# First node stage of a graph kernel moved beside the ranking of edge list 1, with its statistics and copies on ScalarE

## The diff under test

The first node stage becomes a function of its own on ScalarE and TensorE, placed ahead of the dealing of list 1. ScalarE takes the sums and the sums of squares of the rows of x by its accumulators, normalizes each tile, and makes every copy out of PSUM, those of the embeddings too; TensorE adds the bias by a matmul of one row; VectorE only inverts the deviations and adds two bias vectors, between the scan and the counts of `list_1`. The tiles go one by one through a chain with a turn of lag between its steps. x is loaded in five chunks, ahead of the cleared slots; the six weights of this stage have a semaphore of their own. Keys and values go through two staging buffers of five tiles into `kv_tab`. The scattered columns go from 112 to 96, so the dealing has 38 steps for 36.

```diff
-    SCATTERED = 112
+    SCATTERED = 96
...
+        past = column
+        staged = [region_b[0:NP, NT * J1 // 2:NT * J1 // 2 + CH * 2 * D], staged_x[0:NP, :]]
...
         @block.sync
             load_list(0, src, dst)
+            for c in range(NCH):
+                for lo, hi in HALVES:
+                    sp.dma_start(X[lo:hi, c * CH:(c + 1) * CH, :], node(x)[lo:hi, c * CH:(c + 1) * CH, :]).then_inc(s_back[c], 16)
             sp.wait_ge(s_empty, 1)
             sp.dma_start(slot_tab.rearrange("(p t) d -> p t d", p=128), slots_).then_inc(s_cleared, 16)
-            for lo, hi in HALVES:
-                sp.dma_start(X[lo:hi, :, :], node(x)[lo:hi, :, :]).then_inc(s_x, 16)
...
+                if l == 0:
+                    for c in range(NCH):
+                        sp.wait_ge(NS[0]["projc"], (c + 1) * CH)
+                        for lo, hi in HALVES:
+                            sp.dma_start(node(kv_tab)[lo:hi, c * CH:(c + 1) * CH, :], staged[c % 2][lo:hi, :, :]).then_inc(NS[0]["tab"], 16)
+                        sp.wait_ge(NS[0]["tab"], LANDED * (c + 1))
+                        sp.sem_inc(NS[0]["kvst"], 1)
...
                 if l == 0:
+                    sp.wait_ge(D_[0]["all"], 1)
                     load_list(1, ffn_edges[1, :], ffn_edges[0, :])
...
         @block.scalar
+            def first_node_stage():
+                s = NS[0]
+                for c in range(NCH):
+                    act.wait_ge(s_back[c], LANDED)
+                    for t in range(c * CH, (c + 1) * CH):
+                        nc.scalar.activation(junk[:, t % CH, :], X[:, t, :], ACT.Identity, scale=-1.0 / DM, accum_out=minus_mean[:, t:t + 1]).then_inc(s["means"], 1)
+                    act.wait_ge(s["means"], (2 * c + 1) * CH)
+                    for t in range(c * CH, (c + 1) * CH):
+                        nc.scalar.activation(junk[:, CH + t % CH, :], X[:, t, :], ACT.Square, bias=minus_mean[:, t:t + 1], accum_out=squares[:, t:t + 1]).then_inc(s["means"], 1)
+                act.wait_ge(s["means"], 2 * NT)
+                act.wait_ge(s_const, 1)
+                nc.scalar.activation(std[:, :], squares[:, :], ACT.Sqrt, scale=1.0 / DM, bias=eps[:, 0:1]).then_inc(s["std"], 1)
+                act.wait_ge(s["stats"], 1)
+                for k in range(NT + 4):
+                    if k < NT:
+                        if k >= 3:
+                            act.wait_ge(s["xT"], k - 2)
+                        nc.scalar.activation(xn0[:, k % 3, :], X[:, k, :], ACT.Identity, scale=std[:, k:k + 1], bias=minus_shift[:, k:k + 1]).then_inc(s["norm"], 1)
+                    t = k - 1
+                    if 0 <= t < NT:
+                        act.wait_ge(s["xT"], t + 1)
+                        if t >= 2:
+                            act.wait_ge(s["emb"], t - 1)
+                        nc.scalar.copy(xnT0[:, t % 2, :, :], bank(t % 2)[:, 0:2 * NP].rearrange("p (a n) -> p a n", a=2)).then_inc(s["xTc"], 1)
+                    t = k - 2
+                    if 0 <= t < NT:
+                        act.wait_ge(s["emb"], t + 1)
+                        nc.scalar.copy(EMB[:, t, :], bank(2)[0:NP, 0:D]).then_inc(s["embc"], 1)
+                    t = k - 3
+                    if 0 <= t < NT:
+                        act.wait_ge(s["eT"], t + 1)
+                        if t >= 2:
+                            act.wait_ge(s["proj"], t - 1)
+                        nc.scalar.copy(eT0[:, t % 2, :], bank(3)[:, 0:NP]).then_inc(s["eTc"], 1)
+                    t = k - 4
+                    if t >= 0:
+                        act.wait_ge(s["proj"], t + 1)
+                        if t % CH == 0 and t >= 2 * CH:
+                            act.wait_ge(s["kvst"], t // CH - 1)
+                        nc.scalar.copy(Q[:, t, :], bank(4 + t % 2)[0:NP, 0:D])
+                        nc.scalar.copy(staged[t // CH % 2][:, t % CH, :], bank(4 + t % 2)[0:NP, D:3 * D]).then_inc(s["projc"], 1)
...
+            first_node_stage()
             for step in range(STEPS1):
...
         @block.tensor
+            def first_node_stage():
+                s = NS[0]
+                for k in range(NT + 3):
+                    if k < NT:
+                        pe.wait_ge(s["norm"], k + 1)
+                        if k >= 2:
+                            pe.wait_ge(s["xTc"], k - 1)
+                        for a in range(2):
+                            last = nc.tensor.transpose(bank(k % 2)[:, a * NP:(a + 1) * NP], xn0[:, k % 3, a * 128:(a + 1) * 128], ident[0:NP, 0:NP])
+                        last.then_inc(s["xT"], 1)
+                    t = k - 1
+                    if 0 <= t < NT:
+                        pe.wait_ge(s["xTc"], t + 1)
+                        if t >= 1:
+                            pe.wait_ge(s["embc"], t)
+                        for a in range(2):
+                            nc.tensor.matmul(bank(2)[0:NP, 0:D], xnT0[:, t % 2, a, :], wP[:, a, :], start=(a == 0), stop=False)
+                        nc.tensor.matmul(bank(2)[0:NP, 0:D], ones[0:1, 0:NP], bP[0:1, :], start=False, stop=True).then_inc(s["emb"], 1)
+                    t = k - 2
+                    if 0 <= t < NT:
+                        pe.wait_ge(s["embc"], t + 1)
+                        if t >= 1:
+                            pe.wait_ge(s["eTc"], t)
+                        nc.tensor.transpose(bank(3)[:, 0:NP], EMB[:, t, :], ident[0:NP, 0:NP]).then_inc(s["eT"], 1)
+                    t = k - 3
+                    if t >= 0:
+                        pe.wait_ge(s["eTc"], t + 1)
+                        if t >= 2:
+                            pe.wait_ge(s["projc"], t - 1)
+                        nc.tensor.matmul(bank(4 + t % 2)[0:NP, 0:3 * D], eT0[:, t % 2, :], wqkv[:, 0, :], start=True, stop=True).then_inc(s["proj"], 1)
+                    if k == 0:
+                        count_tiles(0)
+                    if k == 1:
+                        count_past(0)
+                pe.wait_ge(s["xTc"], NT)
...
+            pe.wait_ge(s_w_first, 16 * N_FIRST)
             count_edges(0)
-            count_tiles(0)
-            count_past(0)
+            first_node_stage()
...
         @block.vector
             def list_1():
...
                 own.did(v.tensor_tensor_scan(cnt_p, hot_p, hot_p, 0.0, ALU.add, ALU.max))
-                own.wait()
+                dve.wait_ge(NS[0]["std"], 1)
+                own.did(v.reciprocal(std[:, :], std[:, :]))
+                dve.wait_ge(s_w_first, 16 * N_FIRST)
+                own.did(v.tensor_tensor(bP[:, :], bP[:, :], bPos[:, :], ALU.add))
+                own.wait()
+                v.tensor_tensor(minus_shift[:, :], minus_mean[:, :], std[:, :], ALU.mult).then_inc(NS[0]["stats"], 1)
...
             for l in range(2):
-                node_stage(l)
                 if l == 0:
                     add_scattered()
+                else:
+                    node_stage(l)
```

More of the change, by code:

```diff
@@ L127, in parts @@
                 at += n
-        part_of, kt, pay, pos, tcol, key1, pay1, column, past = parts(
-            region_c, J1, J1, J1, J1, J1, J1, J1, T1, T1)
+        part_of, kt, pay, pos, tcol, key1, pay1, column, staged_x, xn0, xnT0, eT0 = parts(
+            region_x[:, NT * DM:], J1, J1, J1, J1, J1, J1, J1, T1, CH * 2 * D, 3 * DM, 2 * 2 * NP, 2 * NP)
+        past = column
+        staged = [region_b[0:NP, NT * J1 // 2:NT * J1 // 2 + CH * 2 * D], staged_x[0:NP, :]]
+        staged = [a.rearrange("p (k d) -> p k d", k=CH) for a in staged]
+        xn0 = xn0[0:NP, :].rearrange("p (r d) -> p r d", r=3)
+        xnT0 = xnT0.rearrange("p (r a n) -> p r a n", r=2, a=2)
+        eT0 = eT0.rearrange("p (r n) -> p r n", r=2)
         column_i = column.bitcast(i32)
@@ L190, in graph_block_kernel @@
         rden = rden.rearrange("p (t h) -> p t h", t=NT)
+        minus_mean, squares, minus_shift = sb("minus_mean", [NP, NT]), sb("squares", [NP, NT]), sb("minus_shift", [NP, NT])
+        eps = sb("eps", [NP, 1])
         hot = [region_b[0:P1, 0:NT * J1 // 2].bitcast(f16), hot2[0:P2, :].bitcast(f16)]
@@ L212, in graph_block_kernel @@
         hn = sb("hn", [NP, NT, DG])
+        junk = region_c[0:NP, 0:2 * CH * DM].rearrange("p (k d) -> p k d", k=2 * CH)
         adm = sb("adm", [NP, NT, 2, HG])
@@ L259, in graph_block_kernel @@
         bank16 = lambda i: PS[:, i, :].bitcast(bf16)
-        total = [bank(4)[0:NT, 0:1], bank(6)[0:NT, 40:41]]
-        up_to = [bank(5)[0:NT, 0:1], bank(6)[0:NT, 41:42]]
+        total = bank(6)[0:NT, 40:41]
+        up_to = bank(6)[0:NT, 41:42]
         bases = [bank(6)[0:P1, 0:NT], bank(6)[0:P2, 0:NT]]
@@ L269, in graph_block_kernel @@
         s_lists, s_x, s_w, s_w12 = sem("s_lists"), sem("s_x"), sem("s_w"), sem("s_w12")
+        s_w_first = sem("s_w_first")
         s_iota, s_x_tab = sem("s_iota"), sem("s_x_tab")
@@ L280, in graph_block_kernel @@
         node_sems = ("var", "std", "emb_at", "e5", "eT", "eTc", "proj", "projc", "own")
-        NS = [{k: sem(f"s_{k}{i}") for k in node_sems + of_stage}
```

(76 more changed lines are left out.)

## What the kernel has to compute

```python
def _layernorm(x, axis=-1, eps=1e-05):
    m = jnp.mean(x, axis=axis, keepdims=True)
    v = jnp.var(x, axis=axis, keepdims=True)
    return (x - m) / jnp.sqrt(v + eps)

def _L0_gnn_ref(x, edge_index, W_P_w, W_P_b, W_pos, q1, k1, v1, ...):
    z = x @ W_P_w + W_P_b
    embeds = z + W_pos                       # 3125 x 128
    embeds = gt_layer(edge_index, embeds, q1, k1, v1, ln1_s, ln1_b)
    ...
# gt_layer: q = embeds[rows] @ qT, k = embeds[cols] @ kT, v = embeds[cols] @ vT,
# attention per edge with 8 heads, sums over the edges of each node, layer norm

x = x + _L0_gnn_ref(_layernorm(x), edge_index, ...)
x = x + _L0_ffn_ref(_layernorm(x)[None], ...)[0]
```

## The kernel as it stood

| what | value |
|---|---|
| time, median of 3 runs | 2212.41 us (2212.24 to 2214.39) |
| profiled execution, its own time | 2213.55 us |
| its span | 2211.7 us |
| VectorE busy | 1726.6 us (78%) |
| TensorE busy | 1475.5 us (67%) |
| GpSimd busy | 1299.2 us (59%) |
| ScalarE busy | 811.9 us (37%) |

### One profiled run, no edit

One profiled execution on the slowest core, in us unless ns is written; L12 is line 12 of the kernel. 1 busy time (PEld: TensorE's weight loads), 2 busy tenths in 40 slices (PEclk: granted clock), 3 DMA queues, 4 the chain that ended last, 5 costly groups with the idle time before them and its releaser, 6 DMA issues. The chain is left out here.

```text
span 2211.7 us, 35009 instructions
## 1 busy us (share of the span) xinstructions
PE 1475.5 (67%) x9210; PEld 1268.7 (57%) x9211; DVE 1726.6 (78%) x4167; ACT 811.9 (37%) x2282; POOL 1299.2 (59%) x1232
## 2 busy tenths in 40 slices
PE   0596755666656564576676666772799988888860
PEld 0353545656555563266665566661598888886760
DVE  8998347777777876588887888877479999997678
ACT  0696421111111111433333333331366677663320
POOL 0588547777777773177777777760067777770000
PEclk9998778776877875778888887776589999998555
DMA  4000223333333333233333333343111211226213
GB/s 95 1 2 2 44 87 101 100 98 100 100 98 100 99 100 41 74 99 102 100 101 101 99 99 101 99 84 108 35 29 36 45 36 36 45 36 169 58 43 109
DMA packets 71194, 166.59 MB, mean 75 GB/s; under 512 B 24865, under 2 KB 34067, under 8 KB 70782
## 3 DMA queue, kind: packets, MB, share of 16 engines
q0 software_dynamic: 52560, 112.66, 20.5%
q1 hardware_dynamic: 17702, 48.89, 7.9%
q10 hardware_dynamic: 770, 3.20, 0.4%
HBM read 138.15 MB, written 26.39 MB: 74 GB/s over the span
## 5 line engine op out<-in xcount | busy, mean ns | idle before, releaser
L439 POOL DMA_INDIRECT region_k<-kv_tab,idx x832 | 851.7, 1024 | 368.7 <-issue 214.8
L747 PE MATMUL PS<-ident,region_x 128*125 128x128 bf16 x848 | 112.9, 268 | 397.8 <-DVE region_x L1236 397.7
L455 POOL DMA_INDIRECT region_c<-gate_tab,idx x280 | 290.0, 1036 | 85.3 <-issue 70.1
L747 PEld LDWEIGHTS PS<-ident,region_x 128*125 128x125 bf16 x848 | 82.0, 165 | 447.3 <-DVE region_x L1236 446.8
L781 PE MATMUL PS<-region_c,region_v 125*128 x1680 | 316.9, 349 | 0.5 <-ACT region_v L554 0.5
L756 PE MATMUL PS<-region_v,region_x 128*125 128x136 f32 x1664 | 314.5, 349 | 0.0
L1281 DVE TENSOR_TENSOR region_a<-PS,region_k 128x512 f32<-128x512 f32 x208 | 143.6, 690 | 217.4 <-DMA region_k<-kv_tab,idx 134.1
L756 PEld LDWEIGHTS PS<-region_v,region_x 128*125 128x125 f32 x1664 | 296.4, 257 | 0.0
L563 ACT ACTIVATE region_v<-att 128x32 f32<-128x32 f32 x208 | 47.7, 229 | 643.4 <-DVE att L1289 643.4
L781 PEld LDWEIGHTS PS<-region_c,region_v 125*128 125x128 f32 x1680 | 280.2, 251 | 0.8 <-issue 0.8
L1254 DVE TENSOR_TENSOR region_x<-PS,region_x 125x136 f32 x832 | 242.2, 291 | 20.5 <-PE PS L756 7.6
(11 more groups left out here) (247 smaller groups left out, 2480.9 us busy)
## 6 DMA issues: line engine op xcount, KB each, us to landing
region_k<-kv_tab,idx POOLq DMA_INDIRECT x832
expert_tab<-region_k SPq DMA_DIRECT2D x25, 448.0 KB
region_a<-expert_tab SPq DMA_DIRECT2D x13, 448.0 KB
kv_tab<-region_b SPq DMA_DIRECT2D x10, 560.0 KB
region_c<-gate_tab,idx POOLq DMA_INDIRECT x280, 2.5
region_x<-in_x SPq DMA_DIRECT2D x1, 2800.0 KB
x_tab<-region_x SPq DMA_DIRECT2D x5, 560.0 KB
region_x<-x_tab SPq DMA_DIRECT2D x1, 2800.0 KB
```

The lines of the kernel that those rows point to most:

```text
L439: nc.gpsimd.indirect_dma_start(out=kv[:, g % RB1, j, :], out_offset=None, in_=kv_tab, in_offset=bass.IndirectOffsetOnAxis(ap=idx[0][:, g * ...
L455: nc.gpsimd.indirect_dma_start(out=GAT[:, c, :], out_offset=None, in_=gate_tab, in_offset=bass.IndirectOffsetOnAxis(ap=idx[1][:, c:c + 1], ...
L747: last = nc.tensor.transpose(bank16(par)[0:S_.shape[2], j * 128:(j + 1) * 128], S_[:, j, :], ident16[:, :])
```

## On the chip

Change in run time: -2.2%.

The changed kernel takes 2163.89 us (median of 4 runs, 2161.5 to 2165.73) against 2212.32 us for the kernel before (4 runs, 2206.74 to 2214.39). The ratio is 0.9779, with a 95% interval of 0.9763 to 0.9795: 48.4 us saved, 45 to 52 by the interval. The forecast was 2162 us, in a range of 2148 to 2178.

A forecast was written before the change was run, and what follows sets the result against it. The opening was held bound by a sequence: ranking, dealing, first node stage, then layer 1's gathers. With the stage taken out, gathers start near 248 instead of 298 us, 50 us saved: 2162 us, range 2148 to 2178.

The forecast's parts named there:

- The statistics hide behind VectorE's scan, and the chain starts near 37 us: First node stage, ScalarE: 50 operations at about 0.4 us, hidden behind x's load and VectorE's scan; tiles start near 37 us.
- A turn of the chain takes 2.4 us, and the chain ends near 107 us: Node stage's tiles on ScalarE and TensorE: 2.4 us per tile with hand-offs, 29 turns in 70 us, ending near 107 us.
- The dealing of 38 steps ends near 244 us: Dealing of list 1, startable once ScalarE leaves the node stage: 38 steps of 3.6 us, ending near 244 us.
- The scatters are done at 232 us and read back by 240, ahead of the dealing: GpSimd's 96 scatters ahead of the gathers: 1.64 us each from 74 us, ending at 232 us, read back by 240 us.
- The stage, about 91 us, leaves the sequence: Opening: the node stage, about 91 us, moves from behind the dealing to ScalarE and TensorE at program start.
- The rest of the program stays: Everything after the gathers start: claimed unchanged, with gathers near 248 instead of 298 us and 50 us saved.
- The other side: turns of over 4.5 us at a low clock: Chain turns over 4.5 us start the dealing after 165 us; kernel ends near 2217 us; chance of slower 0.03.

## Afterwards

### Why the prediction was right, and where it was not

The forecast of 2162 us met 2163.89 us, and the gain has the cause it named: the first node stage, which stood between the dealing and the gathers, is off that path. The first gather of the key and value table starts at 244.76 us where it started at 297.98; the time fell by 48.4 us. Several steps of the sum were off, in both directions, and that they cancel to 2 us is luck: the gathers had been expected at 248 us and came 3.2 us earlier, and the rest of the program took 3.8 us longer than before.

- *The statistics hide behind VectorE's scan, and the chain starts near 37 us.* It started at 35.25. ScalarE's square root ended at 34.46 us and VectorE's scan at 34.64: hidden, with 0.2 us to spare.
- *A turn of the chain takes 2.4 us, and the chain ends near 107 us.* It ended at 104.15, (104.15 - 35.25) / 29 = 2.38 us a turn. The mean was right by luck: most turns took 3.66 us until about 71 us and 1.97 us from there on, because TensorE's matmuls ran at little more than half their later rate in the first part (1.06 us for four of them, then 0.60). The single estimate had neither number in it. It also counted the normalizing of a tile like a copy, 368 to 378 ns; it takes 609 ns.
- *The dealing of 38 steps ends near 244 us.* VectorE took its result at 237.43, 6.4 us earlier than the sum has it. Some 4 us of that are the start, at 102.86 us in place of 107. The rest is the step: over the same stretch as in the forecast, from the first operand to the taking of the result, it took (237.43 - 102.86) / 38 = 3.54 us in place of 3.6.
- *The scatters are done at 232 us and read back by 240, ahead of the dealing.* This step failed. The readback started at 239.62 and landed at 243.33, and VectorE, done with the dealing, waited 4.27 us for it. The scatters began 2 us late, at 76.11 us: the ranking on VectorE shares TensorE with the first turns of the chain and waits 2.40 us for the map of tiles where it had waited 1.08, and the three small operations that VectorE does for the stage add 0.4 us. They also took 1.68 us each in place of 1.64. The 1.64 is a mean over two paces in the kernel before, mostly 1.42 us a scatter beside the dealing and 1.19 us behind it, each with 0.30 us ahead of it; in the changed kernel most of the scatters run beside the dealing. So in this profile the scatters of GpSimd, not ScalarE and the dealing, set the start of the gathers. With 112 scattered columns in the changed kernel, which takes two steps off the dealing and adds 16 scatters, VectorE waited 28.30 us, the gathers started 22.3 us later and the ratio to the kernel before was 0.9889 for 0.9779. The other end is close: in a run of the changed kernel with 100 extra matmuls of TensorE ahead of the chain, the slow turns lasted until 78 us, the dealing ended 4.5 us later and the readback began 1.9 us earlier; the gathers started at 245.04 us, now behind the dealing. The extra matmuls need not be the cause, as the slow turns lasted as long in the run with 112 scattered columns. Why they last to 71 us in one execution and to 78 us in two others is not shown.
- *The stage, about 91 us, leaves the sequence.* That gives the larger part of the saving, but not all of it, as the stage also became shorter. With 96 scattered columns alone the kernel before starts its gathers at 305.23 us, two dealing steps later; with the new stage, its statistics at the start but its chain behind the dealing, at 268.25; with the chain beside the ranks too, at 244.76. So 37.0 us come with the new stage and its early statistics, 23.5 us from the chain's place, and 7.25 us are paid for two more dealing steps: 37.0 + 23.5 - 7.25 = 53.2 us. Of the 37.0 us, 16.4 are the statistics, which VectorE had run behind the dealing (214.58 to 231.01 us in the kernel before with 96 columns) and which so left the sequence too. Another 16.0 are the chain itself, from its first normalized tile to the issue of its last write: 70.1 us in that kernel, 54.1 us in the new form behind the dealing. They are not shown to be the form alone: the old chain started after TensorE had idled for 19.76 us, at a granted clock of 0.66 to 0.86 until 270 us, and the new one ran at 1.00. The old chain beside the ranks was not run. The chain's place gives less than the chain's length, because ScalarE and TensorE also serve the dealing: VectorE waits 27.8 us for them before it can deal.
- *The rest of the program stays.* From the first gather to the end it took 1913.7 us before and 1917.5 us after in the two profiled executions. The difference lies in layer 2, and is not shown to belong to the change: from the first gather of layer 2 to the loads of the expert weights it is 566.7 us before and 572.6 after, but in the changed kernel 566.8 us with 112 scattered columns and 567.9 us with the extra matmuls, and 568.9 us in the kernel before with 96 scattered columns. The rows of the kernels before and after, in this order (timelines):

```profile
930.12 0.94 POOL L439 DMA_INDIRECT region_k<-kv_tab,idx  x1 [79.16 <-SPq L298]
...
1496.85 0.84 SPq L372 DMA_DIRECT2D region_a<-in_L_ffn_W  x2
```

```profile
874.45 0.95 POOL L465 DMA_INDIRECT region_k<-kv_tab,idx  x1 [80.60 <-SPq L309]
...
1447.08 0.84 SPq L398 DMA_DIRECT2D region_a<-in_L_ffn_W  x2
```

- *The other side: turns of over 4.5 us at a low clock.* Turns of 3.66 us came for half of the chain's time. The changed kernel's profile does not give the low clock for them, but the run with the extra matmuls does: it has the same turns and the same 1.06 us for the four matmuls at a granted clock of 0.50. The mean turn, 2.38 us, stayed far from the price named for this side.

### What to carry to other kernels

When a stage is moved under another, look for what each engine of the cover does next: the work moved here went into ScalarE's idle 74.8 us, ran on beyond them and held up the dealing, which ScalarE and TensorE also serve, so of 53 to 69 us of chain only 23.5 us were gained by the place. Two branches that meet (the dealing and the scatters) are to be forecast with the pace that each has while the other runs; a few us decide which one ends last. And a new form and a new place are two changes: time each alone before the gain is put down to one.

### What the runs showed of the hardware

- TensorE's clock stayed low under a busy chain. In the run with the extra matmuls the granted clock was 0.50 (1.2 GHz) from 36 to 78 us, with TensorE busy for 23.94 of 24.00 and 18.00 of 18.00 us, after 10.12 idle us; it was 1.00 (2.4 GHz) from 80 us. What ended the low stretch is not shown: TensorE was as busy in it as behind it. With the chain behind the dealing, where TensorE came from dense f16 matmuls at 1.00, nearly all its turns took 1.96 to 1.97 us, and the whole 53 us.
- The granted clock given for a stretch can be wrong: in the changed kernel it is given as 1.00 for the slow stretch too, where the four matmuls of a tile took 1.06 us, as against 0.60 later. In the run with the extra matmuls, 1.06 us for the same four stands in a stretch given as 0.50.

```profile
55.00:65.00 10.00, 10.00 (x33) 7.20 (x32) 9.97 (x3) 5.30 (x18) 0.00 (x0) 1.00 0.12 34
...
75.00:85.00 10.00, 10.00 (x58) 7.15 (x57) 0.03 (x1) 8.31 (x32) 7.29 (x6) 1.00 0.27 65
```

  Both stretches are full of work, with 33 and 58 instructions. The Trainium skill, page "TensorE: Matmul & The Clock Gate", section "Seeing it yourself", warns that the clock events of a trace are not reliable on this chip; the trace agrees, and the matmul rows decide.
- A scatter costs more while VectorE deals: in the changed kernel its row is mostly 1.19 us while VectorE waits and mostly 1.42 us while it deals, each with 0.30 us before it.

```profile
79.26 1.19 POOL L451 DMA_INDIRECT slot_tab<-region_v  x1 [0.30 <-issue]
...
231.43 1.42 POOL L451 DMA_INDIRECT slot_tab<-region_v  x1 [0.30 <-issue]
```

  The Trainium skill, page "GPSIMD Engine Reference", section "1. Specifications", says that GpSimd shares its SBUF interfaces with VectorE and contends with some of its instructions. The two rows fit that; no run here took the sharing away by itself.
